# Two-layer language model tower: the write and the read of each attention unit's maxima issued by ScalarE in place of SyncE

## What was changed

SyncE's function `maxima` is gone. Two events are put into the list that all engines walk: MOUT (write unit u-1's maxima to DRAM) behind the eighth step and MIN (read them back) behind the thirteenth, or at the list's end if it is shorter. ScalarE issues both; its MIN waits until the write has landed. TensorE, which waited for the read before B of that unit, still does.

```diff
--- before.py
+++ after.py
@@ -834,7 +834,12 @@
     out += steps[3:8]
     if (u - 3).exists():
         out += [("OUT", 0)]
-    return out + steps[8:]
+    if (u - 1).exists():
+        out += [("MOUT", 0)]
+    out += steps[8:13]
+    if (u - 1).exists():
+        out += [("MIN", 0)]
+    return out + steps[13:]
 
 
 def walk(eng, stage, groups):
@@ -953,25 +958,11 @@
                 sp.dma_start(vu[:, u.buf].rearrange("p t h c -> p t (h c)"),
                              vsrc.rearrange("o (t p) c -> p (o t) c", p=P)).then_inc(done, 16)
 
-            def maxima(u):
-
-                if not u.exists():
-                    return
-                sp.wait_ge(s["topT"], MROWS * u.value + MROWS)
-                if u.after(2):
-                    sp.wait_ge(s["m_in"], 16 * (u - 1).value)
-                spot = m_dram[u.par, :, 0:HG * S]
-                sp.dma_start(spot.rearrange("r (q n) -> q r n", n=P), topT[:, u.par]).then_inc(s["m_out"], 16)
-                sp.wait_ge(s["m_out"], 16 * u.value + 16)
-                sp.dma_start(qa[KROWS:KROWS + MROWS, u.buf].rearrange("r h n -> r (h n)"),
-                             spot).then_inc(s["m_in"], 16)
-
             def stage(u):
                 if u.i is None and u.n == 0:
                     scores_in(u)
                     values_in(u)
                 scores_in(u + 1)
-                maxima(u - 1)
                 values_in(u + 1)
 
 
@@ -1051,6 +1042,8 @@
                                                prob[:, v.par, h, j, 0:have], start=(j == 0), stop=(j == TG - 1),
                                                tile_position=(0, VW * h), skip_group_check=True)
                         mm.then_inc(s["pv"], 1)
+                    elif what in ("MOUT", "MIN"):
+                        pass
                     elif what == "TOP":
                         v = u - 1
                         pe.wait_ge(s["max"], v.slots(na, na[v.hg]))
@@ -1096,6 +1089,18 @@
                         if v.after(2):
                             act.wait_ge(s["turned"], (v - 1).value)
                         act.copy(outT[0:AR, v.par, :], psO[0:AR]).then_inc(s["outT"], 1)
+                    elif what == "MOUT":
+                        v = u - 1
+                        act.wait_ge(s["topT"], MROWS * v.value + MROWS)
+                        if v.after(2):
+                            act.wait_ge(s["m_in"], 16 * (v - 1).value)
+                        act.dma_start(m_dram[v.par, :, 0:HG * S].rearrange("r (q n) -> q r n", n=P), topT[:, v.par]
+                                      ).then_inc(s["m_out"], 16)
+                    elif what == "MIN":
+                        v = u - 1
+                        act.wait_ge(s["m_out"], 16 * v.value + 16)
+                        act.dma_start(qa[KROWS:KROWS + MROWS, v.buf].rearrange("r h n -> r (h n)"), m_dram[v.par, :, 0:HG * S]
+                                      ).then_inc(s["m_in"], 16)
             walk(act, stage, groups)
 
         @block.vector
```

## The computation

```python
# layer 0: causal attention, q and k rotated
scores = jnp.einsum('bhsd,bhtd->bhst', Q, K) / jnp.sqrt(jnp.float32(D_K))
scores = jnp.where(causal[None, None], scores, -jnp.inf)
attn = jax.nn.softmax(scores, axis=-1)
out = jnp.einsum('bhst,bhtd->bhsd', attn, V)
# layer 1: the same with a window for each head, v = k, and a gate
mask = (j <= i)[None] & (j > i - windows[:, None, None])
att = jax.nn.softmax(jnp.where(mask[None], att, -jnp.inf), axis=-1)
gated = (jnp.einsum('bhts,bhsd->bhtd', att, v).transpose(0, 2, 1, 3) * gates[..., None])
```

## Where the time went without the edit

| what | value |
|---|---|
| time before, median of 3 | 1988.36 us (1982.5 to 1988.54) |
| profiled execution: time, span | 1984.21 us, 1982.4 us |
| first attention, 330 to 450 us: PE, DVE, ACT busy | 109.21, 80.11, 70.71 us |
| the same stretch: granted TensorE clock, DMA share | 1.00, 0.91 |
| second attention, 1070 to 1203 us: PE, DVE, ACT busy | 106.67, 66.69, 52.35 us |
| the same stretch: granted TensorE clock, DMA share | 0.90, 0.41 |
| one exponential (ACT, 464 in all) | 536 ns mean |

### One profiled run, no edit

The page is one execution under the profiler, slowest core; times in us unless marked ns, Lnnn a source line. Parts: engine busy times, 40 slices in busy tenths (PEclk is TensorE's granted clock), DMA queues, the critical chain, the costliest instruction groups (busy, mean ns, idle before and its releaser), DMA issues. The chain is left out here.

```text
span 1982.4 us, 32827 instructions
## 1 busy us (share of the span) xinstructions
PE 1343.5 (68%) x9797; PEld 1057.9 (53%) x9798; DVE 1010.4 (51%) x1870; ACT 636.2 (32%) x1271; POOL 720.4 (36%) x596
## 2 busy tenths in 40 slices
PE   0466637999998837254441896466059879999997
PEld 0255524555555724143331675445049868887886
DVE  0688835676665454657773554645114323333332
ACT  0022213565566312132220443122013323433333
POOL 6166643555552011123337002001730034454453
PEclk9788867999999878677775998778569989999999
DMA  1023337999994000033332440220000074435431
GB/s 27 18 80 113 114 117 157 258 247 253 256 252 126 6 6 0 17 106 103 98 105 56 98 113 13 77 77 6 6 11 32 33 238 104 111 74 150 111 54 27
DMA packets 161663, 190.87 MB, mean 96 GB/s; under 512 B 27028, under 2 KB 137052, under 8 KB 161604
## 3 DMA queue, kind: packets, MB, share of 16 engines
q1 hardware_dynamic: 133044, 129.24, 23.5%
q0 software_dynamic: 28560, 60.91, 12.0%
HBM read 112.89 MB, written 78.25 MB: 96 GB/s over the span
## 5 line engine op out<-in xcount | busy, mean ns | idle before, releaser
L1122 DVE TENSOR_REDUCE att_top<-att_psA 128x2 f32<-128x1024 f32 (+8 forms) x256 | 245.3, 986 | 187.2 <-PE att_psA L998 119.3
L1092 ACT ACTIVATE att_prob<-att_psB 128x512 f32<-128x512 f32 (+4 forms) x464 | 231.7, 536 | 138.0 <-PE att_psB L1017 72.0
L2175 POOL DMA_INDIRECT out<-ffn1c_y,ffn1c_table x72 | 114.2, 1586 | 179.6 <-ACT ffn1c_y L2288 100.8
L997 PE MATMUL att_psA<-att_ka,att_qa 96*128 96x384 bf16 (+3 forms) x512 | 126.6, 312 | 31.9 <-POOL att_mask_kNone L913 30.7
L1016 PE MATMUL att_psB<-att_qa,att_ka 98*128 98x256 bf16 (+3 forms) x512 | 128.1, 303 | 4.8 <-ACT att_prob L1092 2.2
L1050 PE MATMUL att_psO<-att_prob,att_vu 128*32 128x128 f32 (+7 forms) x1408 | 106.0, 405 | 35.1 <-ACT att_prob L1092 35.0
L2164 POOL DMA_INDIRECT ffn1c_rows<-normed_rows,ffn1c_table x72 | 71.0, 986 | 151.4 <-DVE ffn1c_gate L2336 127.7
L2316 DVE TENSOR_TENSOR ffn1c_hid<-ffn1c_psG,ffn1c_sil 128x512 f32<-128x512 f32 x72 | 49.8, 691 | 143.9 <-PE ffn1c_psG L2216 143.9
L2216 PE MATMUL ffn1c_psG<-ffn1c_w_h,ffn1c_xh 128*128 x288 | 97.9, 422 | 10.7 <-DMA ffn1c_w_l<-experts_lo 7.3
L998 PE MATMUL att_psA<-att_mask_qNone,att_idb 128*128 128x128 bf16 x512 | 101.9, 226 | 0.0
L1017 PE MATMUL att_psB<-att_mask_kNone,att_idb 128*128 128x128 bf16 x512 | 98.1, 220 | 0.0
(11 more groups left out here) (365 smaller groups left out, 3667.7 us busy)
## 6 DMA issues: line engine op xcount, KB each, us to landing
prep_raw<-in_w_all POOLq DMA_DIRECT2D x27, 512.0 KB, 6.9
experts_hi<-prep_hi POOLq DMA_DIRECT2D x27, 512.0 KB, 3.6
experts_lo<-prep_lo POOLq DMA_DIRECT2D x27, 512.0 KB, 4.4
ffn1c_w_h<-experts_hi SPq DMA_DIRECT2D x8, 1536.0 KB
ffn1c_w_l<-experts_lo SPq DMA_DIRECT2D x8, 1536.0 KB
qkv_near<-near_keys SPq DMA_DIRECT2D x32, 320.0 KB, 4.3
v_rows<-qkv_vaug SPq DMA_DIRECT2D x8, 1024.0 KB, 4.9
att_vu<-v_rows SPq DMA_DIRECT2D x32, 256.0 KB, 3.5
```

The source lines that it names most:

```text
L997: pe.matmul(out, q, ka[0:KROWS, u.buf, h, 0:cols], start=True, stop=True)
L1092: act.activation(dst, src, ACT.Exp, scale=0.25).then_inc(s["exp"], 1)
L1122: dve.tensor_reduce(dst, src, AX.X, ALU.max).then_inc(s["max"], 1)
L2175: pool.indirect_dma_start(out=rows_out, in_=y[:, t.buf, :], in_offset=None, out_offset=bass.IndirectOffsetOnAxis(ap=table[:, t.value:t.val ...
```

## Timing with the edit

Run time went up by 2.8%.

The changed kernel takes 2040.64 us (median of 8 runs, 2037.97 to 2046.2) against 1985.56 us before (median of 8, 1982.5 to 1989.63): slower by 55 us, ratio 1.0279 with a 95% interval of 1.0264 to 1.0294. Its profiled execution has a span of 2039.7 us.

What follows compares the result with a forecast made beforehand. TensorE and ScalarE, hand in hand, were taken as the bound. Issue 0.56 + wait 0.3 - idle 0.35 = 0.5 us a unit gives 16 us, plus 5 in the second attention: 21 us more, 2009 us, range 1986 to 2058.

Steps and rivals of the forecast that it cites:

- time on ScalarE in mid-unit passes into the unit: First attention: ScalarE idles only 0.17 to 0.33 us in mid-unit, so time added after the fifth exponential passes almost whole.
- Little to win on SyncE: Taking two issues and two waits off SyncE, which was not on the path, wins at most some 8 us.
- 0.56 us in a unit for the two issues: First attention: the write's issue, 0.31 us, and the read's, 0.25 us, are added to ScalarE in each unit.
- 0.3 us in a unit for the wait: First attention: the write lands about 2.3 us from its issue, so ScalarE waits 0.3 us beyond the third exponential.
- 5 us in the second attention: Second attention: emptier in DMA, but the read is late in its shorter unit; 0.3 us for 16 units.
- The path to 2058: First attention: the write still queues behind the loads, ScalarE stands 2.2 us in every unit; time about 2058 us.

## Review

### Why the prediction was right in direction and wrong in size

**The main cause.** ScalarE, which feeds TensorE through two score slots, has to stand in the middle of a unit's exponentials until a DMA write to DRAM has landed. With the read given back to SyncE, and only that wait left on ScalarE, the kernel took 2027.8 us; without the wait it took 1986.8 us, and the kernel before 1985.6. So the wait by itself costs 41 us of the 55. In the changed kernel's trace it is 36.3 us in 22 of the first attention's 32 units, less 9.4 us of other waits that it replaced, and with the 11.6 us by which ScalarE waited longer for PV, the products of the exponentials with the values, behind falls of TensorE's clock it makes up the 39.0 us by which that attention grew. Most of the rest is SyncE's loads, which now leave ahead of the maxima's transfers: 5.3 us at the start and some 6 us in the second attention.

**Slower, because time on ScalarE in mid-unit passes into the unit: right.** The forecast was that ScalarE has only 0.17 to 0.33 us of slack between exponentials and that TensorE stands soon after. The units of the first attention, put at 10.2 us, grew from 10.41 to 11.67 us on average, and TensorE shows 26.4 us of new waits for exponentials.

**Little to win on SyncE: right.** The forecast was at most 8 us for SyncE's two issues and two waits. Before, TensorE had waited 5.0 us in all for reads of maxima. With both issues and both waits on ScalarE but the read behind the last exponential, the 28 units of the first attention that no late read held took 10.29 us in place of 10.41: 3.2 us won.

**0.56 us in a unit for the two issues: wrong, it is about nothing.** The issue's 0.31 us ran beside an exponential in progress, and the idle time behind it stayed 0.18 us. With both issues on ScalarE but the read behind the last exponential, the idle times in mid-unit were those of before. Only behind a wait does the read's issue show: the exponential follows 0.36 us after that issue began (488.30 to 488.66), against 0.09 us where SyncE issued the read (557.67 to 557.76). The forecast had read a duration on the queue as busy time of the engine.

**0.3 us in a unit for the wait: the step that failed most. It was 1.3 us in the 22 units that waited.** The forecast took 2.3 us from the write's issue to its landing, an estimate between the quickest of 1.3 us and a write behind six loads of 6.07 us, on the ground that a queue of its own would spare it most of the loads. It landed after 2.9 us at the median, over a unit that its lateness had already stretched, and after 5.0 us with the read given back to SyncE, where no exponential was held up. In the 22 units that waited, the wait was 36.3 / 22 = 1.65 us, 1.32 more than the 0.33 of idle time in its place. In the other units of the first attention the write had landed in time, above all right after a unit that had been held up longest. The Trainium skill, DMA: Bandwidth & Descriptors, section "Issuing engines are not separate DMA queues", states that DMAs issued by ScalarE, SyncE and GpSimd run on the same 16 DMA engines and interleave. By that rule a new queue does not take the write out of the loads' traffic; the 5.0 us agree.

**The fall of TensorE's clock: not in the forecast.** PV of a unit of the first attention took 2.36 us at the upper clock and 3.91 us where the granted clock fell to a mean of 0.59. PV was long in seven units, six of them right behind a stand of 1.96 us or more, and the wait for PV grew by 11.6 us in the sum. With the wait alone it grew by 15.2 us, in nine units, three of them behind stands of only 1.34 to 1.83 us; eleven other stands there, of up to 1.80 us, had none behind them, so the length of the stand alone does not decide. A stand of TensorE with another cause, 3.09 us for a late read where ScalarE had no wait in mid-unit, was also followed by the lower level (0.50). That the stands bring the falls rests on this order in three traces and on the absence of both in that stretch before; no run removed the falls and kept the stands.

**The start of the first attention: not in the forecast.** It came 5.3 us later. SyncE, freed of its wait for the maxima, had a further unit's loads in flight when the first write was issued, and that write took 6.0 us where it had taken 1.36. With the wait and the read given back to SyncE, and so its order of before, the first exponential followed 3.8 us after the write's issue, as in the kernel before (3.85), where the changed kernel has 8.4.

**5 us in the second attention: half in size, and for another reason.** The forecast took 0.3 us in each of 16 units because the read comes late in its short list. The attention grew by 9.7 us. ScalarE's wait is not the reason, as with the wait alone it took 111.31 us and without it 110.55. Nor is the read's place in the list: in one unit ScalarE issued the read 1.71 us ahead of the copy of PV's result and TensorE waited 0.69 us for it, and where SyncE issued the read of the same unit, also 1.71 us ahead of that copy, TensorE did not wait. What differs is the loads. In six units of the changed kernel SyncE, which no longer waits for maxima, had begun the next loads 0.2 to 1.0 us before the read, and TensorE waited; with the read back between SyncE's loads none of the six waits was there, and the attention took 110.55 us against 107.94 before and 117.62 changed. So of the 9.7 us 6.3 (117.62 less 111.31) went with the read back on SyncE, and 0.8 with ScalarE's wait; 2.6 us stay with the write alone on ScalarE, nearly all in one unit near the end, and their cause stays open. That the loads ahead of the read make the 6.3, and not the engine that issues it, is read from the order: in the changed kernel itself the reads that left 0.3 to 0.5 us ahead of the loads were not waited for. No run kept the read on ScalarE and moved the loads.

**The sum.** Forecast 16 + 5 = 21 us; the trace has 39.0 + 5.3 + 9.7 = 54.0. The direction was right and the range (1986 to 2058 us) held the 2040.6 us, but the loss was more than twice the 21 us. The path to 2058 that the forecast named, a write that comes back late while ScalarE stands 2.2 us in every unit, some 70 us, is nearest to what happened: it stood 36.3 us, 1.65 in each of 22 units. The falls of the clock, the later start and the reads behind the loads, which no term held, brought much of the rest.

### What to carry to other kernels

A DMA that must wait for another DMA does not belong in the program of an engine on the critical path: its issue is cheap there, the wait in front of it stops all that follows. If it has to be there, put the wait where the engine idles anyway; that one edit took the change from 55 to 19 us of loss. And a queue with a wait in it also paces what it issues behind: taking the wait away lets loads run ahead of the one small transfer that somebody needs. Here that cost 5.3 us at the first attention's start and some 6 us in the second attention.

### What the runs showed of the hardware

- An issue on ScalarE's queue, 0.31 us in the trace, overlaps an activation that is running; the next activation starts with the same 0.18 us of idle time.
- A write of 8 KB on ScalarE's own queue took 1.3 to 6.0 us to land, with medians of 2.9, 3.1, 4.0 and 5.0 us in four kernels that differ only in who waits for it and in who issues the read, and where (32 writes each, in the first attention). The same write on SyncE's queue, behind loads, took 5.8 us at the median.
- A read of 6 KB issued 0.2 to 1.0 us after SyncE had begun a unit's loads kept TensorE waiting 0.38 to 1.45 us in six units; issued 0.3 to 0.4 us before the loads, in the same units of another run, it kept it waiting in none.
- Stands of ScalarE in mid-unit, and of TensorE with it, were followed by a fall of the granted clock in the next PV, 32 matmuls of 2.36 us that then took 3.66 to 4.50 us: behind all twelve stands of 1.93 us or more in two traces, and behind four of the thirty shorter ones.
